# A quantized gated feed-forward kernel on eight cores: the seam between its two projections by token quarters, and the output bias moved to stage one

**Profiler page.** One profiled execution on the slowest core, in us unless ns is written; L12 is line 12 of the kernel. 1 busy time (PEld: TensorE's weight loads), 2 busy tenths in 40 slices (PEclk: granted clock), 3 DMA queues, 4 the chain that ended last, 5 costly groups with the idle time before them and its releaser, 6 DMA issues.

```text
span 3149.0 us, 33058 instructions; the slowest of 8 cores (3130.6 to 3149.0 us)
## 1 busy us (share of the span) xinstructions
PE 2971.0 (94%) x13516; PEld 1391.8 (44%) x13516; DVE 1262.1 (40%) x977; ACT 1113.2 (35%) x867; POOL 73.9 (2%) x20
## 2 busy tenths in 40 slices
PE   7889699996999999999999999998599999999997
PEld 4555344443444444444444444444244444444443
DVE  3344422221444444444555545454722504406201
ACT  3666566564444444444444443453000100100101
POOL 0000000000000000000000000000201020010100
PEclk7777699998999999999999999999799999999999
DMA  7999599996677777676999999984835636627421
GB/s 226 318 310 322 202 332 334 321 324 223 229 260 250 242 250 249 235 264 222 266 252 253 271 265 273 253 242 154 299 147 176 253 134 211 230 107 265 176 80 67
DMA packets 142661, 746.94 MB, mean 237 GB/s; under 512 B 12336, under 2 KB 29040, under 8 KB 61936
## 3 DMA queue, kind: packets, MB, share of 16 engines
q1 hardware_dynamic: 142512, 744.85, 73.1%
HBM read 598.00 MB, written 146.80 MB: 237 GB/s over the span
## 4 chain that ended last, share of the span: by engine, by line
PE 69%; DMA 17%; DVE 4%; ACT 4%; issue 4%; DVEq 1%; SPq 0%; ACTq 0%
PE pA L592 17%; PE pB L592 17%; PE pB L626 14%; PE pA L626 14%; DMA os<-ow 9%; DMA os<-vw 5%; PE pA L529 2%; PE pA L525 2%; DMA wst<-gw 1%; PE pB L502 1%; DMA hb<-vw 1%; ACT habs L1012 1%; ACT wst L960 1%; DVEq L831 1%; DMA hs<-h_scr 1%
## 5 line engine op out<-in xcount | busy, mean ns | idle before, releaser
L592 PE MATMUL pA<-X,wq 128*128 128x512 bf16 x4096 | 898.5, 380 | 14.5 <-DVE sg L817 7.1
L592 PE MATMUL pB<-X,wq 128*128 128x512 bf16 x4096 | 897.3, 380 | 7.0 <-DVE hb L823 5.3
L592 PEld LDWEIGHTS pA<-X,wq 128*128 128x128 bf16 x4096 | 400.8, 98 | 502.6 <-issue 24.3
L592 PEld LDWEIGHTS pB<-X,wq 128*128 128x128 bf16 x4096 | 400.9, 98 | 493.5 <-issue 13.5
L626 PE MATMUL pA<-owb,hq 128*128 128x512 fp8e4 x2048 | 446.5, 381 | 27.9 <-DVE hq L870 27.9
L626 PE MATMUL pB<-owb,hq 128*128 128x512 fp8e4 x2048 | 443.3, 379 | 0.0
L1025 ACT ACTIVATE junk<-zb,cols 128x2048 bf16<-128x2048 f32 x16 | 31.8, 1990 | 900.8 <-DVE cols L896 900.8
L626 PEld LDWEIGHTS pA<-owb,hq 128*128 128x128 bf16 x2048 | 200.9, 98 | 272.3 <-issue 32.8
L626 PEld LDWEIGHTS pB<-owb,hq 128*128 128x128 bf16 x2048 | 200.3, 98 | 241.7
L960 ACT ACTIVATE wst<-wst,cols 128x2048 int32<-128x2048 f32 x128 | 254.1, 1987 | 17.8 <-DVEq L747 17.8
L977 ACT ACTIVATE os<-os,cols 128x2048 int32<-128x2048 f32 x64 | 128.1, 2002 | 371.4 <-DMA os<-ow 371.4
(11 more groups left out here) (99 smaller groups left out, 1284.8 us busy)
## 6 DMA issues: line engine op xcount, KB each, us to landing
os<-ow SPq DMA_DIRECT2D x128, 1024.0 KB, 10.0
wst<-gw SPq DMA_DIRECT2D x124, 1024.0 KB, 12.9
wst<-vw SPq DMA_DIRECT2D x64, 1024.0 KB, 7.9
h_scr<-hb SPq DMA_DIRECT2D x64, 1024.0 KB, 13.0
hs<-h_scr SPq DMA_DIRECT2D x64, 1024.0 KB, 8.4
owb<-oq_scr SPq DMA_DIRECT2D x64, 1024.0 KB, 6.6
os<-vw SPq DMA_DIRECT2D x32, 1024.0 KB, 16.3
hb<-vw SPq DMA_DIRECT2D x32, 1024.0 KB, 16.1
```

The costliest lines, as they stand in the source:

```text
L592: mm = e.matmul(ps[:, n * 512:(n + 1) * 512], wq[j % NWQ][:, k, :], X[:, k, n * 512:(n + 1) * 512], start=(k == 0), stop=(k == NK - 1))
```

**Old kernel.**

| | before |
|---|---|
| time, median of 3 runs | 3158.16 us |
| profiled execution: its own time | 3150.51 us |
| profiled execution: span of the slowest core | 3149.0 us |
| PE / DVE / ACT / POOL busy | 2971.0 / 1262.1 / 1113.2 / 73.9 us |
| DMA, mean over the span | 237 GB/s |
| first projection, one job of 64 matmuls | 13.81 us |
| second projection, one block d of 256 matmuls | 55.25 us |
| hs<-hs,shrow (L863), one piece | 2.32 us |
| hq<-hs (L870), one piece, in the timeline | 1.23 us |

**Task.**

```python
# attention-like layer: y = (((u @ Wb) @ Ws -> butterfly) @ Wc) @ Wm + D*u ;  x = layernorm(u + y)
def bit_linear(x, w, b):
    gamma_x = clip(max(|x|, axis=-1), 1e-5)            # one scale for each token
    x_dq = clip(round(x * 127/gamma_x), -128, 127) * gamma_x/127
    gamma_w = clip(mean(|w|), 1e-5)                    # one scale for the whole weight
    w_dq = clip(round(w / gamma_w), -1, 1) * gamma_w
    return x_dq @ w_dq.T + b
h   = silu(bit_linear(x, gate_w, gate_b)) * bit_linear(x, val_w, val_b)   # 8192 hidden
out = layernorm(x + bit_linear(h, out_w, out_b))                          # model width 2048
```

**Change tried.** The last job of the first projection is taken out of PSUM, multiplied with its gate, and put into hmax by quarters of 512 tokens. The scales of the first 512 tokens are transposed out and back within that job; those of the other 1,536 within block 0 of the second projection, after pieces 3 and 8. Four buffers hs (aliases of wst) replace three, and their first loads, and those of the weights owb, are issued before the last job ends. The rounded out_w lies in DRAM in the order in which it is made: its stores are contiguous in 4 KB a partition (1 KB before), its loads in 1 KB (8 KB before). GpSimd adds the output bias to x1 in stage one, once x1 was rounded (v_xq), and the store of x1 waits for that; the bias is loaded at the start. ACT's sums of |w| write over their own input in place of two junk tiles.

```diff
-NHS = 3
+NHS = 4
...
-    oq_scr = nc.dram_tensor("oq_scr", [4, 4, 128, 16, 512], FP8,
+    oq_scr = nc.dram_tensor("oq_scr", [NH // 2, 128, 4, 2, 512], FP8,
                             kind=scr_kind).ap()
...
-            e.wait_ge(v_x1, s + 1)
+            e.wait_ge(g_x1, s + 1)
...
         load_ut(0)
         load_ut(1)
+        e.dma_start(obb[:, :], ob_h[:, :]).then_inc(d_ob, 16)
         for s in range(NT):
             for j in range(s * NAB, (s + 1) * NAB):
...
             e.dma_start(
-                oq_scr[:, b // 8, :, r:r + 2, :].rearrange("n p k d -> p n (k d)"),
-                oqb[b % 2][:, :, :, :].rearrange("p n k d -> p n (k d)")
+                oq_scr[b].rearrange("p n k d -> p (n k d)"),
+                oqb[b % 2][:, :, :, :].rearrange("p n k d -> p (n k d)")
...
-        while oq_due < NH // 2:
-            store_oq(oq_due)
-            oq_due += 1
-        store_h(NH - 1)
...
+            if g == 0:
+                done = 1 + max(VORDER.index(i) for i in range(4 * c, 4 * c + 4))
+                for i in range(2):
+                    e.wait_ge(st_h[i], 16 * ((done + 1 - i) // 2))
...
         def load_ow(w):
             if w >= NOW:
                 e.wait_ge(p_ch, 4 * (w - NOW) + 4)
-            e.dma_start(owb[w % NOW][:, :, :], oq_scr[(w // 4) % 4, w % 4]
+            else:
+                for i in range(2):
+                    e.wait_ge(st_oq[i], 16 * 4 * (w + 1))
+            b = w % 4 * 8
+            e.dma_start(owb[w % NOW][:, :, :]
+                        .rearrange("p (b k) d -> p b (k d)", k=2),
+                        oq_scr[b:b + 8, :, w // 4 % 4]
+                        .rearrange("b p k d -> p b (k d)")
                         ).then_inc(d_ow[w % NOW], 16)
 
...
-        e.wait_ge(p_job, NJ)
-        for i in range(2):
-            e.wait_ge(st_h[i], 16 * (NH // 2))
-            e.wait_ge(st_oq[i], 16 * (NH // 4))
+        e.wait_ge(v_wq, NJ)
         for q in range(NHS):
             load_hs(q)
-        for w in range(NOW):
-            load_ow(w)
-        e.wait_ge(p_shrow, 1)
-        e.dma_start(obb[:, :], ob_h[:, :]).then_inc(d_ob, 16)
-        for t in range(4):
-            load_x1(0, t)
+        while oq_due < NH // 2:
+            store_oq(oq_due)
+            oq_due += 1
+        e.wait_ge(v_oq, NH)
+        load_ow(0)
+        load_ow(1)
+        store_h(NH - 1)
+        e.wait_ge(p_job, NJ)
+        load_ow(2)
+        load_ow(3)
         for q in range(NHS, 16):
             load_hs(q)
+            if q == 9:
+                e.wait_ge(v_bch, 2)
+            if q >= 9 and q % 2 == 1:
+                load_x1(0, (q - 9) // 2)
...
+        def turn_max(s0, s1, dst):
+            for s in range(s0, s1):
+                mm = e.transpose(dst[:, (s - s0) * 128:(s - s0 + 1) * 128],
+                                 hmax[:, s * 128:(s + 1) * 128], idf[:, :])
+            mm.then_inc(p_mt, 1)
+
+        def turn_spread(s0, s1, dst):
+            for s in range(s0, s1):
+                mm = e.transpose(dst[:, (s - s0) * 128:(s - s0 + 1) * 128],
+                                 spread[:, s * 128:(s + 1) * 128], idf[:, :])
+            mm.then_inc(p_shrow, 1)
+
...
+                    if j == NJ - 1 and n == 2 and k == 8:
+                        e.wait_ge(v_lastmax, 1)
+                        turn_max(0, 4, pset[0])
+                    if j == NJ - 1 and n == 3 and k == 10:
+                        e.wait_ge(v_bch, 1)
+                        turn_spread(0, 4, pset[0][:, 512:2048])
...
+                if j == NJ - 1 and n < 3:
+                    mm.then_inc(p_lastq, 1)
             mm.then_inc(p_job, 1)
...
+                if d == 1:
+                    e.wait_ge(v_shrow, 2)
...
+                    if d == 0 and c == 4:
+                        e.wait_ge(v_lastmax, 4)
+                        turn_max(4, NT, pset[1])
+                    if d == 0 and c == 9:
+                        e.wait_ge(v_bch, 2)
+                        turn_spread(4, NT, pset[1])
...
-        take_max(NH - 1)
-        e.wait_ge(p_mt, 1)
...
+        def take_last(n):
+            t = slice(n * 512, (n + 1) * 512)
+            h = hb[(NH - 1) % 2]
+            if n < 3:
+                e.wait_ge(p_lastq, n + 1)
+            else:
+                e.wait_ge(p_job, NJ)
+            if n == 0:
+                e.wait_ge(st_h[(NH - 1) % 2], 16 * ((NH - 1) // 2))
+            e.tensor_tensor(h[:, t], pset[(NJ - 1) % 2][:, t], srow[:, t],
+                            ALU.mult)
+            if n == 0:
+                e.wait_ge(a_silu, NH)
+            e.drain()
+            op = e.scalar_tensor_tensor(h[:, t], h[:, t],
+                                        vbc[:, NH - 1:NH], sg[0][:, t],
+                                        ALU.add, ALU.mult)
+            if n == 3:
+                op.then_inc(v_h, 1)
+            else:
+                op.then_inc(v_lasth, 1)
+
+        def max_last(n):
+            t = slice(n * 512, (n + 1) * 512)
+            e.wait_ge(a_lastabs, n + 1)
+            e.tensor_tensor(hmax[:, t], hmax[:, t], habs[:, t], ALU.max
+                            ).then_inc(v_lastmax, 1)
+
+        def scales(s0, s1, src):
+            ns = s1 - s0
...
+            e.tensor_reduce(mh, src[:, 0:ns * 128]
+                            .rearrange("p (s t) -> p s t", t=128),
+                            AX.X, ALU.max)
...
+            e.tensor_copy(spread[:, s0 * 128:s1 * 128]
+                          .rearrange("p (s t) -> p s t", t=128),
+                          sh.unsqueeze(2).to_broadcast([128, ns, 128])
+                          ).then_inc(v_bch, 1)
+
+        def take_shrow(s0, s1, src):
+            e.tensor_copy(shrow[:, s0 * 128:s1 * 128],
+                          src[:, 0:(s1 - s0) * 128]).then_inc(v_shrow, 1)
+            e.drain()
+
+        def scale_h(q):
             g = q // 16
             e.wait_ge(d_hs[q % NHS], slot_count(q, NHS))
-            e.tensor_tensor(hs[q % NHS][:, :, :], hs[q % NHS][:, :, :],
+            e.tensor_tensor(hs[q % NHS], hs[q % NHS],
                             shrow[:, g * 512:(g + 1) * 512].unsqueeze(1)
                             .to_broadcast([128, 4, 512]), ALU.mult)
+
+        def round_h(q):
+            if q > 0:
+                scale_h(q)
...
-                    e.wait_ge(g_x1, s + 1)
+                    e.wait_ge(d_x1[s % NZ], slot_count(s, NZ))
...
+        take_last(0)
+        max_last(0)
+        take_last(1)
+        e.wait_ge(p_mt, 1)
+        scales(0, 4, pset[0])
+        max_last(1)
+        take_last(2)
+        e.wait_ge(p_shrow, 1)
+        take_shrow(0, 4, pset[0][:, 512:2048])
+        scale_h(0)
+        e.wait_ge(p_job, NJ)
+        round_h(0)
+        take_last(3)
+        max_last(2)
+        max_last(3)
+        for q in range(1, 6):
+            round_h(q)
+        e.wait_ge(p_mt, 2)
+        scales(4, NT, pset[1])
+        for q in range(6, 11):
+            round_h(q)
+        e.wait_ge(p_shrow, 2)
+        take_shrow(4, NT, pset[1])
+        for q in range(11, 16):
             round_h(q)
         for g in range(NG):
             for n in range(4):
...
+            elif j == NJ - 1:
+                e.wait_ge(v_max, v)
+                for n in range(4):
+                    if n < 3:
+                        e.wait_ge(v_lasth, n + 1)
+                    else:
+                        e.wait_ge(v_h, NH)
+                    t = slice(n * 512, (n + 1) * 512)
+                    e.activation(habs[:, t], hb[v % 2][:, t], AF.Abs
+                                 ).then_inc(a_lastabs, 1)
...
         e.wait_ge(d_ob, 16)
         for s in range(NT):
-            e.wait_ge(d_x1[s % NZ], slot_count(s, NZ))
-            e.tensor_tensor(zb[s % NZ][:, :], zb[s % NZ][:, :], obb[:, :],
+            e.wait_ge(v_xq, s + 1)
+            e.tensor_tensor(x1b[s % 2][:, :], x1b[s % 2][:, :], obb[:, :],
                             ALU.add).then_inc(g_x1, 1)
 
```

More of the change, by code:

```diff
@@ L118, in build_program @@
     zs = keep("zs", [128, 16])
-    junk = [keep("junk%d" % i, [128, 2048], BF16) for i in range(2)]
+    junk = keep("junk", [128, 2048], BF16)
+    wst = [keep("wst%d" % i, [128, DM]) for i in range(NWS)]
+    os_ = [keep("os%d" % i, [128, DM]) for i in range(2)]
+    park = keep("park", [128, TOK])
+    habs = keep("habs", [128, TOK])
     p12 = contextlib.ExitStack()
@@ L129, in build_program @@
     srow = shared("srow", [128, TOK])
-    wst = [shared("wst%d" % i, [128, DM]) for i in range(NWS)]
     ph1 = contextlib.ExitStack()
@@ L137, in build_program @@
     utb = [first("utb%d" % i, [128, 8, UT]) for i in range(4)]
-    ub = [first("ub%d" % i, [128, DM]) for i in range(2)]
-    x1b = [first("x1b%d" % i, [128, DM]) for i in range(2)]
     xq = [first("xq%d" % i, [128, DM], BF16) for i in range(2)]
+    obb = first("obb", [128, DM])
     dgm = first("dgm", [128, NK, 128])
@@ L149, in build_program @@
     ph1.close()
+    ub = os_
+    x1b = [park, habs]
     ph2 = contextlib.ExitStack()
@@ L157, in build_program @@
```

(79 more changed lines are left out.)

**Predicted.** The prediction took TensorE to bound both projections, standing still only at the seams. It summed 3158 - 30 + 16 = 3144 us, rounded down to 3142 us, with a range of 3118 to 3170 us.

**After the run.** Faster: a run takes 1.4% less time than it did.

The changed kernel is faster: it took 3112.9 and 3114.7 us where the kernel before took 3157.1 and 3158.2 us, a ratio of 0.9861 with a 95% interval of 0.9819 to 0.9904. Run again on another chip, where it took 3114.8 us (median of 4 runs), the ratio was 0.9832 (0.9784 to 0.9880). That is 44 us, and 53 us in the repeat. All ratios compare fast runs only; in slow ones, which both kernels have, the cores of one die show a lower granted clock.

What follows compares the result with a forecast made beforehand.

Steps and rivals of the forecast that it cites:

- The seam's term: Between the two projections: of 49.9 us that TensorE loses, about 30 us are gained, 42 at most.
- the 16 us of stage one: Loss in stage one and the loads behind it, from the later store of x1 and the bias: 16 us.
- 5 us for the start: At the seam: the second projection starts some 5 us after the last job of the first ends.
- 3 for VectorE's pace: After the start: VectorE needs 3.5 us a piece beside 3.45 us of matmuls, so TensorE waits about 3 us more.
- 5 for pieces behind the queue: Second projection: pieces after the fourth still come by DMA behind weights and the store of h; 5 us left for it.
- the seam's second stall: Second projection, after 48 matmuls: TensorE stands another 21.6 us until piece 3 of h has come.
- the 2 us that I rounded the sum down: From 3144 us to 3142 us, for the GpSimd adds that leave the seam.
- 5 us for holes in the queue: Middle of stage one, which moves over 300 GB/s: a hole in the DMA queue costs 5 us.
- 8 us for the last store of x1: End of stage one: the last store delays the first projection's loads by about 8 us, paid in full.
- 3 us for the bias: 1 MB more ahead of TensorE's wait for the value sums: 3 us at the same rate.
- the rival in which all 16 tiles lose 9 us: Stage one: each tile passes its hole to ACT's sums, 144 us lost, about 3265 us; slower by over 2% got 0.05.
- the 1 KB loads of weights should hide under 55 us blocks: Second projection: weight loads in 1 KB pieces stay hidden under its blocks; no cost put in the sum.

**Why the prediction was wrong on the size and right on the seam.**

I predicted 3142 us (3118 to 3170), a gain of 16 us, from 30 us won at the seam between the projections and 16 us lost in stage one. Measured were ratios of 0.9861 and 0.9832, that is about 3114 us: 44 to 53 us won. The seam's term came out; the 16 us of stage one did not, and a gain of 19 to 27 us that stood in no term came on top.

**Main cause.** Two gains of like size make the outcome. The seam, from the start of the last first-projection job to block 1 of the second projection, fell from 121.1 to 94.5 us; and the 49 jobs in which out_w is rounded and stored fell from 695.4 to 676.8 us (705.9 to 678.5 us in a second pair of profiles), because the stores of the rounded out_w became contiguous in 4 KB pieces instead of 1 KB. With the old layout alone put back (stores and loads, but that stretch has only the stores) it took 692.7 us again; with the new layout as the only change to the kernel before it took 677.6 us and the kernel's ratio was 0.990 (0.9877 to 0.9923). Whether it is the size of the pieces or their stride in DRAM was not tried.

**The seam, right in size.** I took 49.9 us of loss (TensorE idle between the last job and the second projection, and in its first block), left the transposes in, and allowed 5 us for the start, 3 for VectorE's pace and 5 for pieces behind the queue: 30 us. The runs gave 26.6 and 27.7. The start came 10 us after the last job, not 5: TensorE waited for the first weights, which lay behind four pieces of h in the queue; with 8 KB weight pieces it waited 12.7 us for them, with 1 KB pieces 11.6 us, so the piece size isn't the cause. With the four first pieces and the weights loaded only after the job, the same stretch took 104.2 us: early loading is worth 9.7 us, and the quarters, the fourth buffer, the later loads of x1 and GpSimd's absence together about 17. That the total came within 4 us is in part luck: I credited the seam's second stall (21.6 us on the slowest core, 17 to 22 us over the cores) to the quarters, but 5.0 to 6.6 us of it, over the cores, were VectorE held up by GpSimd's adds, and the piece it waited for had 5 MB of bias and x1 ahead of it. Those adds lie within the 49.9 us, so the 2 us that I rounded the sum down for them counted them twice.

**Stage one, wrong.** I charged 5 us for holes in the queue, 8 us for the last store of x1 and 3 us for the bias. With the bias, its load and the wait for it left out, job 25 of the first projection began at 745.0 us; with them at 743.6 and 741.4. Each term fails for its own reason. The queue had no hole: it was full before and after, which the stretch from 100 to 200 us shows (after the length: busy time of each engine, granted clock, DMA share, GB/s), before and then after in the second pair:

```profile
core 6: us, PE busy (x) PEld busy (x) DVE busy (x) ACT busy (x) POOL busy (x), PEclk, DMA share, GB/s
...
100.00:200.00 100.00, 86.91 (x345) 52.77 (x344) 44.78 (x57) 61.62 (x70) 0.00 (x0) 0.70 0.99 323
```

```profile
core 4: us, PE busy (x) PEld busy (x) DVE busy (x) ACT busy (x) POOL busy (x), PEclk, DMA share, GB/s
...
100.00:200.00 100.00, 85.17 (x338) 51.32 (x339) 43.89 (x57) 61.73 (x70) 22.61 (x5) 0.70 0.99 318
```

The 9 us for which SyncE's stream stood at each store were not new: it stood there anyway. Up to 365 us it had waited 193 to 207 us, over the cores of the first pair, for ACT to free a buffer for the next weight load, and 47 to 50 us for x1; after the change it waited 79 to 86 us for ACT and 167 to 172 us for x1 and GpSimd, in total 302 to 308 us against 308 to 314 us. The wait for GpSimd took the place of a wait for ACT, whose sums set the pace of these loads. The bias came in the first 100 us, where the DMA share was 0.78 before and 0.79 after on one core, so that 1 MB found room. And the last store was compared with nothing: before the change SyncE's stream left stage one not at that store but at 364.44 us, when the last transposes were done, 14.7 us after the last x1 was computed (349.78); after the change it left 15.8 us after it (371.65 and 355.81, in a slower core), 1.1 us later and not 8, with the store landed in 4 us, since the queue had run empty (DMA share 0.00 from 360 to 366 us):

```profile
355.81 1.35 DVE L726 TENSOR_SCALAR habs<-os,cols 128x2048 f32<-128x2048 f32 x1 [6.98 <-ACT cols L1026]
...
367.58 0.33 SPq L322 DMA_DIRECT2D x_scr<-habs  x1
...
371.65 0.81 SPq L374 DMA_DIRECT2D os<-vw  x2
```

The 3265 us of the rival in which all 16 tiles lose 9 us don't come out of its terms either: 3158 - 30 + 144 is 3272. No such loss appeared.

**The step that failed most** was to price the new layout only on its load side ("the 1 KB loads of weights should hide under 55 us blocks"), which was true: blocks 1 to 15 took 828.6 us in both (block 0 took 82.1 us with the new layout alone, 78.8 and 79.7 us before it, within the spread of the cores). The store side stood in the sum at nothing, without a reason: I never asked what the 1 KB stores had cost. It was 18.6 us in the first pair and 27.4 us in the repeat. The page before showed it: its DMA line reads 6 and 7 tenths in the slices of jobs 25 to 77 and mostly 9 tenths in those of jobs 78 to 126, for hardly more bytes, as the two stretches of that trace say, and the chain of waits held 9% of loads of out_w:

```profile
core 4: us, PE busy (x) PEld busy (x) DVE busy (x) ACT busy (x) POOL busy (x), PEclk, DMA share, GB/s
745.00:1480.00 735.00, 734.25 (x3389) 332.24 (x3390) 330.70 (x173) 328.93 (x232) 0.00 (x0) 1.00 0.70 242
1484.00:2165.00 681.00, 667.70 (x3077) 300.44 (x3078) 373.20 (x219) 303.62 (x158) 0.00 (x0) 1.00 0.92 253
```

**What to carry to other kernels.**

When a layout changes, price both its sides, and look for stretches in which the DMA engines are busier at about the same GB/s: here it was the sign of bad pieces (0.93 at 247 GB/s against 0.76 at 260), and the loads and stores that shared the queue landed later. Before charging a later issue, find in the trace what the issuing stream waited for at that point before: here the new wait replaced an old one of about the same length and cost nothing that could be seen. Small steady waits of TensorE, 1 to 3 us each, added up to 24.9 us on the slowest core, nearly as much as the conspicuous seam. When several things leave a stall together, a run that takes back one of them prices that one alone.

**What the runs showed of the hardware.**

Pieces of 1 KB from SBUF to DRAM were dear in the mean, pieces of 1 KB the other way were not. Worked out from the packets in the traces, between 1500 and 2150 us: a 1 KB packet of the old stores took 81 to 148 ns in the mean, by core and profile (148 ns on the slowest core of the second pair), so 4 KB took 320 to 590 ns, against 160 to 177 ns for one 4 KB packet of the new stores; the mean of the 8 KB packets beside them fell from between 424 and 457 ns to between 378 and 399 ns. The typical 1 KB store packet was not slow: its median was 46 ns on most cores (60 ns at most), as for the loads, so the cost lies in some slow packets. In the second projection the 1 KB packets of the new loads took 50 to 53 ns in the mean. The Trainium skill, "DMA: Bandwidth & Descriptors", Specifications, gives 512 B as the least transfer for line rate; by that rule 1 KB stores would be free, and this case's traces disagree for the mean of the stores. Whether the piece's size or its 8 KB stride in DRAM does it was not tried.

GpSimd's add over 8 KB a partition held VectorE up before, where the two met at the seam: beside GpSimd's adds, which ran from 2232.42 to 2252.31 us, two operations that take 2.29 and 1.23 us took 4.22 (from 2243.74) and 5.36 us (from 2248.04) in the trace of before. It was so on all eight cores: the first of the two took 3.2 to 4.7 us and ended 2.15 us after the end of the add that it had met, the second took 5.36 us and ended 1.1 us after the next add, which itself took 6.54 us in place of 4.49.

In stage one the add starts during VectorE's copy of X out of PSUM, which stays at 1.22 us, and ends before VectorE's next long operation:

```profile
308.19 1.22 DVE L747 COPY X<-pB 128x2048 bf16<-128x2048 bf16 x1
308.42 4.51 POOL L1136 TENSOR_TENSOR park<-park,obb 128x2048 f32<-128x2048 f32 x1 [19.88 <-DVE gbx L742]
```

The Trainium skill, "SBUF — State Buffer", section "SBUF: two separate sides", says that the two engines hold a shared port pair by an exclusive lock; the rows at the seam agree, since each of the three operations that met another ended as if it had begun only when that one was done.
